# Layer 3's ratio rows turned in one transpose; layer 2's last batch of columns 312 wide

### Which function is being tuned?

```python
# layer 2: h_self + sum over edges, in both directions, of h_nbr
h_self = features @ W0.T + b0 ; h_nbr = features @ W1.T + b1
agg = segment_sum(h_nbr[src], dst)            # src, dst: edges in both directions
y = h_self + agg ; y = relu((y - mean(y)) * rsqrt(var(y) + eps) * gamma + beta)
# layer 3: attention with 4 heads of 64
ft = (feat @ W.T).reshape(n, 4, 64)
e = leaky_relu(a1[src] + a2[dst], 0.2) ; a = exp(e - m[dst]) / s[dst]
out = elu(segment_sum(ft[src] * a[:, :, None], dst))
```

### Which lines change?

In layer 2 a batch's width is cut at the last node, rounded up to 8: 312 columns in the last batch instead of 384. The buffer `both` is laid out so that the columns of all tiles of a batch are contiguous. In layer 3 ScalarE writes the exponentiated ratios to a buffer ordered by head and tile, one transpose turns all 100 columns into 100 rows of 128, one ScalarE copy takes them, and one store writes them.

```diff
+        width = lambda g: min(len(batch(g)) * P, -(-(N - first(g) * P) // 8) * 8)
-        both = buf("l2both", [P, 2, 4, JC, P], F32R)
+        both = buf("l2both", [P, 2, JC, 4 * P], F32R)
             def own_product(g, o):
-                cols = len(batch(g)) * P
+                cols = width(g)
 ...
             for n in range(NQ * JC):
-                cols = len(batch(g)) * P
+                cols = width(g)
 ...
-                    blk = both[:, n % 2, 0:len(batch(g)), j, :]
+                    blk = both[:, n % 2, j, 0:cols]
 ...
-                all_of = lambda t: t[:, 0:nt, :, :].rearrange("p k j d -> p (k j d)")
-                eng.tensor_tensor(all_of(both[:, n % 2, :, :, :]), all_of(ca[n % NB]), all_of(cb[n % NB]), ALU.add).then_inc(s_("sum"), 1)
+                eng.tensor_tensor(both[:, n % 2, :, 0:nt * P].rearrange("p j (k d) -> p k j d", d=P),
+                                  ca[n % NB][:, 0:nt, :, :], cb[n % NB][:, 0:nt, :, :], ALU.add).then_inc(s_("sum"), 1)
 ...
-        rsb = buf("ratio_sb", [H, NP])
+        rx, rsb = buf("ratio_x", [P, H, NT]), buf("ratio_sb", [H * NT, P])
-        pR = psum[:, 6:8, :]
+        pR = psum[:, 6, 0:P]
 ...
-                        eng.wait_ge(s_("rows"), 7)
-                        eng.dma_start(rrows.ap(), rsb[:, :]).then_inc(s_("rr_out"), 16)
+                        eng.wait_ge(s_("rows"), 1)
+                        eng.dma_start(rrows.ap().rearrange("h (t p) -> (h t) p", p=P), rsb[:, :]).then_inc(s_("rr_out"), 16)
 ...
-            eng.activation(rr[:, :, H:2 * H], rr[:, :, H:2 * H], ACT.Exp, scale=-0.8).then_inc(s_("exp"), 1)
-            for g in range(7):
-                w = min(4, NT - 4 * g) * P
-                eng.wait_ge(s_("rowed"), g + 1)
-                eng.activation(rsb[:, 4 * g * P:4 * g * P + w], pR[0:H, g % 2, 0:w], ACT.Copy).then_inc(s_("rows"), 1)
+            eng.activation(rx[:, :, :].rearrange("p h t -> p t h"), rr[:, :, H:2 * H], ACT.Exp, scale=-0.8).then_inc(s_("exp"), 1)
+            eng.wait_ge(s_("rowed"), 1)
+            eng.activation(rsb[:, :], pR[0:H * NT, :], ACT.Copy).then_inc(s_("rows"), 1)
 ...
-            def row(g):
-                if g == 0:
-                    eng.wait_ge(s_("exp"), 3)
-                if g > 1:
-                    eng.wait_ge(s_("rows"), g - 1)
-                for t in range(4 * g, min(NT, 4 * g + 4)):
-                    last = eng.transpose(pR[0:H, g % 2, (t - 4 * g) * P:(t - 4 * g + 1) * P], rr[:, t, H:2 * H], ident[:, :])
-                last.then_inc(s_("rowed"), 1)
+            def all_rows():
+                eng.wait_ge(s_("exp"), 3)
+                eng.transpose(pR[0:H * NT, :], rx[:, :, :].rearrange("p h t -> p (h t)"), ident[:, :]).then_inc(s_("rowed"), 1)
 ...
-                    if p == 0 and ROWS_AT <= k < ROWS_AT + 7:
-                        row(k - ROWS_AT)
+                    if p == 0 and k == ROWS_AT:
+                        all_rows()
```

### What does the profiler show before the change?

The page is one execution under the profiler, slowest core; times in us unless marked ns, Lnnn a source line. Parts: engine busy times, 40 slices in busy tenths (PEclk is TensorE's granted clock), DMA queues, the critical chain, the costliest instruction groups (busy, mean ns, idle before and its releaser), DMA issues. The chain is left out here.

```text
span 2000.5 us, 28981 instructions
## 1 busy us (share of the span) xinstructions
PE 1754.3 (88%) x10480; PEld 1120.0 (56%) x10480; DVE 1262.9 (63%) x1703; ACT 532.5 (27%) x854; POOL 1083.3 (54%) x1646
## 2 busy tenths in 40 slices
PE   4866976879989899888898699999998899999996
PEld 1244862227656576556575477577797354545453
DVE  6874747984443445353345235775656899999995
ACT  1400002004434353444354254350006111111111
POOL 4888888888888888878888883000000600000000
PEclk8955558889999899999899899999998999999998
DMA  9777874004353535353534355319760576667662
GB/s 346 302 287 306 319 273 158 10 1 133 100 197 110 187 129 167 102 194 99 177 120 132 112 178 171 105 57 336 229 217 14 172 247 208 226 224 229 203 229 80
DMA packets 254469, 354.47 MB, mean 177 GB/s; under 512 B 123879, under 2 KB 230044, under 8 KB 247837
## 3 DMA queue, kind: packets, MB, share of 16 engines
q1 hardware_dynamic: 138923, 306.98, 43.0%
q10 hardware_dynamic: 89654, 45.29, 7.7%
q0 software_dynamic: 25792, 0.88, 1.1%
HBM read 221.53 MB, written 131.55 MB: 176 GB/s over the span
## 5 line engine op out<-in xcount | busy, mean ns | idle before, releaser
L423 POOL DMA_INDIRECT table<-valT,idxT x806 | 777.6, 965 | 175.4 <-issue 149.3
L2268 DVE SCALAR_TENSOR_TENSOR wgt<-ratio,l3q,fcj 128x1664 f32<-128x1664 f32 (+1 forms) x195 | 365.8, 1908 | 27.6 <-PE psum L2312 18.4
L2308 PE MATMUL psum<-wgt,big 128*32 128x384 f32 (+1 forms) x3200 | 355.8, 495 | 7.8 <-DVE wgt L2268 7.8
L944 PE MATMUL psum<-region,g 128*128 128x512 f32 (+1 forms) x672 | 291.0, 580 | 35.5 <-DVE region L711 19.1
L944 PE MATMUL psum<-hx,region 128*128 128x257 f32 x1250 | 303.2, 386 | 11.9 <-ACT region L884 6.7
L421 POOL MEMSET rest<- 128x256 f32 x805 | 265.4, 330 | 1.7 <-DMA table<-valT,idxT 1.1
L702 DVE TENSOR_TENSOR big<-big,psum 128x512 f32<-128x512 f32 (+1 forms) x325 | 209.2, 664 | 89.0 <-PE psum L944 68.2
L944 PEld LDWEIGHTS psum<-hx,region 128*128 128x128 f32 x1250 | 229.8, 193 | 48.9 <-ACT region L884 11.5
L2312 PE MATMUL psum<-wgt,l3e 128*32 128x384 f32 (+1 forms) x1600 | 253.5, 494 | 0.0
L2308 PEld LDWEIGHTS psum<-wgt,big 128*32 128x32 f32 x3200 | 140.3, 110 | 143.6 <-issue 128.0
L944 PEld LDWEIGHTS psum<-region,g 128*128 128x128 f32 x672 | 125.3, 198 | 169.6 <-issue 153.4
(11 more groups left out here) (273 smaller groups left out, 1739.8 us busy)
## 6 DMA issues: line engine op xcount, KB each, us to landing
table<-tk SPq DMA_DIRECT2D x25, 3200.0 KB
tk<-table SPq DMA_DIRECT2D x25, 1664.0 KB
fcj<-counts_b SPq DMA_DIRECT2D x20, 2080.0 KB, 8.7
tk<-table SPq DMA_DIRECT2D x25, 1536.0 KB
fcj<-counts_b SPq DMA_DIRECT2D x19, 1920.0 KB, 7.8
counts_t<-region ACTq DMA_DIRECT2D x25, 800.0 KB
counts_b<-region ACTq DMA_DIRECT2D x25, 800.0 KB
table<-valT,idxT POOLq DMA_INDIRECT x806
```

The lines of the kernel that those rows point to most:

```text
L423: eng.indirect_dma_start(out=table, out_offset=bass.IndirectOffsetOnAxis(idxT[:, c:c + 1], 0), in_=valT[:, c, :], in_offset=None).then_inc ...
L944: mm = lambda o, l, r_, st, sp: eng.matmul(o, l, r_, start=st, stop=sp, skip_group_check=True)
L2268: eng.scalar_tensor_tensor(out=tiles_of(wgt[:, n % NW, :]), in0=tiles_of(rb[:, p % 2, :]), scalar=qs[:, k, h:h + 1], in1=cj[:, m % NC, 0:n ...
L2308: eng.matmul(acc[p % 2][at:at + QUARTER, bank, 0:hi - lo], ftx[:, k, h, QUARTER * v:QUARTER * v + QUARTER], wgt[:, (NT * p + k) % NW, lo:h ...
```

### How long did it take before?

| what | us |
|---|---|
| median of the runs | 2000.92 |
| the profiled execution's own time | 2004.59 |
| its span in the trace | 2000.5 |
| layer 2's multiplies of the summed counts, first to last | 1347.3 to 1506.6 |
| VectorE's additions of 3 tiles, each | 2.16 |
| layer 3's first pass, TensorE's steps begin | 1562.3 |
| TensorE's step with four transposes, and without | 2.60 and 1.94 |
| TensorE's step 20 begins, after 0.90 us idle for VectorE | 1608.14 |
| ScalarE's last ratio row ready, store issued | 1591.95 |
| widened row and then the last block load issued | 1595.07 and 1595.47 |
| GpSimd's scaling of one tile, median (shortest) | 2.122 (0.607) |

### Did it help?

The edit hardly moved the run time (-0.35%).

| kernel | median us (runs) | ratio to the kernel before, 95% interval |
|---|---|---|
| before | 2000.56 (8) | |
| changed | 1992.63 (8) | 0.9965 [0.9956, 0.9974] |

The ratio amounts to 7.0 us of 2000.6. The trace of the changed kernel spans 1989.9 us, that of the kernel before 2000.5, and this difference of 10.6 us says too much: layer 2's sums begin at 1347.3 us in the trace before and at 1343.6 in the one after, and the change touches nothing ahead of them.

What follows compares the result with a forecast made beforehand. TensorE was taken to bound layer 2's last batch, and GpSimd's scaled tiles to come last in layer 3's first pass. Savings of 3.2 + 2.8 = 6.0 us turn 2000.9 into 1994.9 us, range 1991.0 to 1998.0.

Steps and rivals of the forecast that it cites:

- 3.0 us in the sums: Layer 2's last batch: 100 multiplies, each 72 columns narrower at 0.415 ns a column, save 3.0 us.
- 0.2 us in the batch's own product: Layer 2's last batch: its own product, also cut to 312 columns, saves 0.2 us.
- weight loads set no floor: Layer 2: twelve full-width transposes take 1.47 us, 122 ns each at most, so 143 ns a multiply is reachable.
- Contiguous reading of the sums: Layer 2: TensorE reading the sums contiguously in the new layout was counted as nothing.
- VectorE's strided writes: Layer 2: 35 additions doubling to about 5.3 us would add about 35 us, 2030 us; slower by over 0.2%: chance 0.03.
- 4.7 us of TensorE's work and waits: Layer 3's first pass: transpose groups' 4.2 us go, one transpose costs about 0.4, 0.90 idle at step 20 goes.
- lets only 2.8 through: Layer 3's first pass: GpSimd's 22 scaled tiles at 2.1 us end near 1613.1, against TensorE's step 24 at 1615.9.
- groups of transposes: Layer 3's first pass: four transposes lengthen a step from 1.94 to 2.60 us; six and a quarter groups cost 4.2 us.
- late block of counts: Layer 3's first pass: the ratio store delays the block; VectorE waits 4.19 us, TensorE idles 0.90 us at step 20.

### Why was the prediction right?

It said 1994.9 us, in a range of 1991.0 to 1998.0, faster by 6.0 us; measured were 1992.63 us and a ratio of 0.9965, 7.0 us. The main cause is that TensorE, which ends last in both places, has less to do: about half of the gain comes from layer 2's last batch and half from layer 3's first pass. With layer 2's part alone the kernel took 1996.26 us and with layer 3's part alone 1995.24, beside 1999.87 for the kernel before; each has the ratio 0.998 [0.9971, 0.9989]. The median spans in the trace say it more sharply: 1995.9 us before, 3.5 less with layer 2's part, 3.0 less with layer 3's, 6.55 less with both.

- **Layer 2, said to save 3.0 us in the sums and 0.2 us in the batch's own product.** Right in mechanism and nearly in size: the 100 multiplies of the last batch went from 17.80 to 14.68 us, 3.1 us, and the own product saved 0.42. The cost of a column came from two widths of the same multiply in the same trace (226 ns for 512 columns, 173 for 384), the forecast for 312 was 143 ns, and 142.5 were measured. The own product was mis-sized by half: its 4 multiplies are recorded as 8 instructions, and each got 0.05 us shorter for 72 columns, 0.7 ns a column, where the column of a sum costs 0.42. The Trainium skill, "TensorE: Matmul & The Clock Gate", section "Back-to-back issue gap", gives N / 2.4 + 2.5 ns as the gap of an isolated multiply of N columns at full clock, which makes 30 ns for 72 columns, an estimate; for that difference the traces agree, with 31 ns. For the whole multiply of 312 columns the same formula makes 132.5 ns, an estimate, and there the measured 142.5 decides.

- **That weight loads set no floor.** Right: twelve full transposes at 122 ns each had shown that loads of 128 columns fit into less than 143 ns, and at 312 columns a multiply still followed its column count.

- **Contiguous reading of the sums counted as nothing, and VectorE's strided writes as the strongest danger.** Neither moved anything: in the batch before the last, whose width did not change, TensorE's 100 multiplies take 17.79 us before and after, and an addition takes 2.82 us for 4 tiles and 2.16 for 3 as it did. The danger was priced with 5.3 us for every doubled addition; twice the traced lengths is 5.7 and 4.3 us, which comes to the same 35 us in all.

- **Layer 3: 4.7 us of TensorE's work and waits taken away, of which GpSimd, which scales a tile of features ahead of each of TensorE's steps, lets only 2.8 through.** Right in mechanism. The load wait vanished, as the ratio rows were stored at 1573.93 us and not at 1591.95, ahead of the block of counts (VectorE idle for 4.19 us, then for none), the seven groups of transposes shrank to one transpose of 0.25 us, and in the last eleven of the pass's 25 steps TensorE's weight loads waited for tiles that GpSimd had just scaled, which made a step 2.09 us long in place of 1.94. GpSimd's 22 tiles now took 45.82 us in place of 37.88; the last ended at 1605.25 us, and TensorE's last step started at 1605.30. In the trace with layer 3's part alone GpSimd began 1.8 us later against TensorE, and TensorE's last step came 1.87 us later too. The measured time does not show this limit by itself: without it the sum would have been 7.9 us and 1993.0, also in the range and as near to the 1992.63. Only the traces decide it.

- **The 4.7 us themselves were a little small.** With three quarters of GpSimd's scaling left out, the stretch from TensorE's first product of the pass to its last step took 48.29 us in place of 53.55, 5.3 us less. The groups of transposes were 4.3 us (six of 0.66 and a last one of 0.34) and not 4.2; the late block of counts cost TensorE 1.1 us, as its step 20 began at 1608.14 us and not at 1607.06, and not only the 0.90 that the profile calls idle; and the pass's first step was 0.3 us shorter in that trace. None of it reached the time, as GpSimd set the end.

- **The size of 2.8 us.** The traces before and after give 3.5 us (from 53.55 to 50.05 us between the first product and the last step). Half of the difference is GpSimd's pace, 2.083 us a tile and not the rounded 2.1; the other half is its start, 4.2 us after TensorE's first product in the changed kernel and 4.5 before. But the stretch scatters: the old layer 3 took 52.79 us in the trace with layer 2's part alone, and the new one 51.92 in the trace with layer 3's part alone, where GpSimd started 6.0 us after TensorE. So pairs of traces give anything from 0.9 to 3.5 us. The 3.0 us by which layer 3's part alone shortened the median span is the better measure, and 2.8 is near it.

- **What lay behind GpSimd** the prediction did not see. With the same scaling reordered so that the head in use came first, TensorE's waits for GpSimd fell to 0.4 us in all, yet the stretch only to 49.18 us: TensorE's last step then began 0.14 us after the end of VectorE's weights for it, 2.09 us apart. With three quarters of the scaling left out VectorE took 1.81 us each and the stretch was 48.29 us, with every step at TensorE's own 1.94 us. So in these traces, one of each kernel, 1.8 us of what the change set free is held back by GpSimd and VectorE slowing each other, about half of it by GpSimd's order and half by VectorE's pace.

Why GpSimd's first tile starts 10.0 to 12.0 us after its previous instruction, differently in each trace, stays open.

### What carries over to other kernels?

Where an engine's idle time goes away, look at who was quick only during that time: the profile before had GpSimd at 2.1 us a tile with VectorE busy and 0.6 with VectorE idle, and that alone priced the new limit. Take the cost of a column from two widths of the same instruction in the trace, for each kind of multiply by itself, and check with the densest weight loads that nothing else sets the pace. A single trace can be several microseconds off in stages that the change does not touch, so compare stretches from a common event; and as such a stretch still moved by 0.8 us in unchanged code, judge differences of that size by the median span of many executions.

### What did the runs show of the hardware?

- VectorE's scalar_tensor_tensor on two on-chip operands takes 1.81 us alone, and GpSimd's multiply of a tile of 256 elements 0.607 us at its shortest, with VectorE idle. While both run, VectorE's follow one another every 2.09 us (10 in 20.94) and GpSimd's every 2.08 (22 in 45.82): one instruction of GpSimd goes by for each of VectorE's. The Trainium skill, "SBUF — State Buffer", section "SBUF: two separate sides", has a shared pair of ports as an exclusive lock, held for a whole instruction, between a VectorE instruction with two such inputs and a GpSimd one that reads. The traces agree that the one holds up the other, with GpSimd's 22 tiles at 45.82 us beside a VectorE without a gap, and at 37.88 where VectorE idled for 4.19 and 0.57 us. They do not show whole instructions shut out: 1.81 and 0.61 us one after the other would be 2.42 us, and 2.09 was measured.
- A store of 50 KB landed in 2.8 us with the queue empty and in 8.1 us right behind a block load of 1.9 MB. The two also differ in shape, 4 rows of 12.5 KB and 100 rows of 512 bytes; no run separates the two causes.
- TensorE's transpose of 100 columns cost the chain 0.25 us, a single one of 4 columns 0.20 and four of them 0.53: the number of transposes counts for more than the width of what they turn. The step that follows is 0.14 us longer in each case (1.43 in place of 1.29 us for its first sixteen multiplies).
